# First graph half in one fp32 product, other load order, and a sigmoid at the start: a graph network with four LSTM levels on one core

## The chip, the cores and the metric

The kernel runs on one core of one Trainium2 chip. The metric is device time in microseconds (us), the median of several executions; lower is better.

## The reference

The input `x` is 128 graphs of 128 nodes (positions) with 128 features, in fp32; `adj` is a 128x128 matrix.

```
h = relu(adj @ (x @ Wg0 + bg0));  h = relu(adj @ (h @ Wg1 + bg1))        # per graph
for p in 1..4:                       # level p: windows of p neighbouring positions
    g = x_t @ Wih[p].T + h_t @ Whh[p].T + bias   # p steps of an LSTM over the window
    c = sigmoid(f)*c + sigmoid(i)*tanh(gg);  h_t = sigmoid(o)*tanh(c)
    h[:, last position of each window] = h_t
x = layernorm(x + h)
x = layernorm(x + diag/upper/lower parts of adj applied to x @ W[0..2] + bias)
```

## The kernel before

The 128 graphs are worked through as eight chunks of 16. Each engine (SP queue, PE, ACT, DVE, POOL) executes a list of tokens, written out by hand in `ORDER`, strictly in that order; a token `kind/chunk.what:banks` is a handful of instructions, and the digits behind the colon are the PSUM banks (0 to 7) it writes. Tokens wait for each other through semaphores; the helper `free(j)` (L1031) makes PE wait until the last reader of the bank of its j-th result is done (`reader`, L388, says who that is).

The graph part is done in halves of eight graphs (1024 columns, two banks, two "quads" of four graphs). For chunk c and half s, in order of dependence:

- `gz` (PE, L1108): eight products of 128 columns, x times adj, in fp32. Each is recorded as two instructions, so a half is a row "x16". `gy` and `gk` are of the same form.
- `ez` (ACT, L668): copies the two banks as rounded fp32r into `z_hi`; `zl` (DVE, L835): the remainder `z_lo`.
- `gh` (PE, L1097 to L1099): times Wg0, for each bank three fp32r products (`hi*hi`, `hi*lo`, `lo*hi`) of 512 columns. It waits for `zl` and for `wg` (DVE, L782, L784), which splits Wg0.
- `eh` (DVE, L848): relu and bias to `h1`; `gy` (PE): times Wg1; `ey` (DVE, L848): bias to `y`, an fp32 tile of 128x1024; `gk` (PE): times adj; `ek` (ACT, L678) and `el` (DVE, L856): relu, and split in `h2_hi`, `h2_lo`.

`b0`, `b1` (PE, L1045, L1054), `bb`, `bc` (DVE, L750, L758) make the biases of the graph part; `gb` (DVE, L764 to L768) splits the weights of LSTM level 1; `wh/.p` (ACT, L662, two instructions) and `wl/.p` (DVE, L776, two) split those of level p = 2, 3, 4 from the tile `room`; `wc` (DVE, L790 to L796) prepares the last layer's.

The LSTM: `x/c.psu` (PE, L1134 to L1136) is the product of the inputs for level p, step s, unit u, three products of 512 columns per gate; `r` the recurrent one; `act/...g|i|f|o` (ACT, L702) the gates; `ig`, `fc`, `c` (DVE) the cell; `th` (ACT, L711) its tanh; `hm` (DVE, L909), `hc`, `h` the output and its split. `x/0.100` is the first LSTM product of all. Level-1 gates of unit 102 write over the tile that unit 100 used, so `act/0.102g` waits for `hm/0.100`.

Loads are all issued by SP (L584 for weights, L594 and L596 for `xg`, the input of a half, L602 for `xt`). `xg/1.s` waits until PE has read the half `gz/0.s` that it overwrites, and the loads behind it in the list wait with it. PE begins with eight products on zeros (L1026) that only raise the clock.

Of the kernel before, what the change touches and what calls it, by code (L numbers as in the profile page):

```python
# [10 lines left out]
QUAD = 4  # L11
# [26 lines left out]
        ld/.adj xf/0.0 xg/0.0 xg/0.1 ld/.bg ld/.w ld/.l1 ld/.2 xg/1.0 xg/1.1 ld/.3 ld/.4 ld/.post xt/0. xg/2.0  # L38
# [5 lines left out]
        gz/0.0:01 b0/.:2 b1/.:3 gh/0.0:01 gz/0.1:23 gy/0.0:01 gh/0.1:23 gk/0.0:01 gy/0.1:23 gz/1.0:45 gk/0.1:23  # L44
# [43 lines left out]
        ez/0.0 wh/.2 ez/0.1 wh/.3 ek/0.0 wh/.4 ez/1.0 ek/0.1 act/0.100g act/0.100i act/0.100o ez/1.1 th/0.100  # L88
# [97 lines left out]
        fc/1.310 c/1.310 hm/1.310 hc/1.310 h/1.310 ig/1.311 fc/1.311 c/1.311 hm/1.311 ig/0.420 hc/1.311 fc/0.420
        h/1.311 c/0.420 ig/1.320 hm/0.420 fc/1.320 hc/0.420 c/1.320 h/0.420 hm/1.320 ig/1.321 hc/1.320 fc/1.321
        h/1.320 c/1.321 hm/1.321 hc/1.321 h/1.321 ig/0.430 fc/0.430 c/0.430 c/1.400 h/0.430 u/0.88 hm/1.400 uh/0.88
        hc/1.400 ul/0.88 h/1.400 u/0.08 zl/3.0 uh/0.08 eh/2.1 ul/0.08 ig/1.410 fc/1.410 c/2.100 c/1.410 ey/2.1
        hm/1.410 hm/2.100 hc/1.410 hc/2.100 h/1.410 h/2.100 c/2.101 rr/0.44 el/2.1 hm/2.101 hc/2.101 ig/1.420  # L190
        h/2.101 fc/1.420 c/1.420 c/2.102 hm/1.420 hm/2.102 hc/1.420 hc/2.102 h/1.420 h/2.102 c/2.103 hm/2.103
        hc/2.103 h/2.103 ig/1.430 fc/1.430 c/1.430 c/2.201 h/1.430 u/1.88 c/2.200 u/1.08 eh/3.0 uh/1.08 vv/0.44
        ul/1.08 rr/0.04 ey/3.0 ss/0.44 zl/3.1 hm/2.200 hm/2.201 hc/2.200 hc/2.201 h/2.200 h/2.201 rr/0.c4 el/3.0
        vv/0.04 o/0.44 ss/0.04 eh/3.1 zl/4.0 o/0.04 c/3.100 hm/3.100 hc/3.100 h/3.100 ig/2.211 fc/2.211 c/2.211
        c/3.101 hm/2.211 hc/2.211 h/2.211 hm/3.101 hc/3.101 h/3.101 ig/2.210 fc/2.210 c/2.210 ey/3.1 hm/2.210 eh/4.0
        hc/2.210 uh/1.88 h/2.210 ul/1.88 rr/0.84 el/3.1 zl/4.1 c/2.301 vv/0.c4 ss/0.c4 hm/2.301 c/2.300 hc/2.301
        h/2.301 hm/2.300 o/0.c4 hc/2.300 c/3.103 h/2.300 hm/3.103 hc/3.103 ig/2.311 h/3.103 fc/2.311 c/2.311
# [233 lines left out]
def build(nc, x, xt_all, adj_t, w_ih, w_hh, b_ih, b_hh, wg0, bg0, wg1, bg1, w_l1, b_l1, out):  # L431
# [3 lines left out]
    with ctx:  # L435
# [586 lines left out]
        def _(pe):  # L1022
# [5 lines left out]
            for token in TOKENS["PE"]:  # L1028
# [36 lines left out]
                elif kind in ("gz", "gh", "gy", "gk"):  # L1065
# [12 lines left out]
                    elif kind == "gh":  # L1078
# [3 lines left out]
                        if at := fresh("wg0_made", ("wg", None, "")):  # L1082
                            pe.wait_ge(S["wg0_made"], at)
# [128 lines left out]
```

## Time and profile before

| | us |
|---|---|
| runs: median (lowest to highest of 3) | 723.76 (722.54 to 723.99) |
| the profiled execution's own time | 721.19 |
| its span, first to last instruction | 719.3 |
| PE / DVE / ACT / POOL busy | 706.8 / 604.6 / 538.4 / 101.8 |

The span is what the trace shows; the profiled execution's time is 1.9 us longer, and the runs' median 4.5 us longer than the span. In a timeline row the first number is the start in us from the span's start, the second how long the instruction (or a merged run of them, "x16") was busy. Matmuls overlap, so the time that one costs is the distance between starts, not its duration.

### The profile page before, as it was taken

How to read it: one execution, taken by the hardware profiler on the slowest of the kernel's cores; microseconds unless marked ns; L12 is line 12 of the kernel's file. 1: busy time of each engine (PE TensorE's matmuls, PEld its weight loads, DVE VectorE, ACT ScalarE, POOL GpSimd, SP SyncE). 2: the span in 40 equal slices, each digit the busy share in tenths (PEclk: the TensorE clock that was granted, in tenths of full speed). 3: DMA queues.
4: the chain of work that ended last, by engine and by line, in shares of the span. 5: the costliest groups of instructions: out<-in, count | busy, mean ns of one | idle time of the engine just before them, and what ended most of it. 6: DMA issues, size and time to landing. Idle time of an engine off the chain costs nothing.

```text
span 719.3 us, 10625 instructions
## 1 busy us (share of the span) xinstructions
PE 706.8 (98%) x3774; PEld 459.0 (64%) x3774; DVE 604.6 (84%) x1206; ACT 538.4 (75%) x1200; POOL 101.8 (14%) x110
## 2 busy tenths in 40 slices
PE   7999999999999999999999999999999999999996
PEld 5886755575767656785577555766785555655563
DVE  4799888798989887798889897799698988779896
ACT  2676786769777787759749876867787978687995
POOL 1000000000111010013101010231202310022465
PEclk9999999999999999999999999999999999999998
DMA  6501000020112000021010000120010001000302
GB/s 192 178 31 31 1 1 1 0 89 1 31 59 88 1 31 1 0 55 58 36 30 0 30 1 1 43 81 25 30 59 1 30 30 60 1 31 3 115 29 88
DMA packets 8836, 28.27 MB, mean 39 GB/s; under 512 B 1232, under 2 KB 2640, under 8 KB 7760
## 3 DMA queue, kind: packets, MB, share of 16 engines
q1 hardware_dynamic: 8784, 27.61, 11.2%
q8 instruction: 29, 0.48, 0.3%
q14 instruction: 23, 0.19, 0.1%
HBM read 19.22 MB, written 8.39 MB: 38 GB/s over the span
## 4 chain that ended last, share of the span: by engine, by line
PE 93%; ACT 4%; POOL 1%; DMA 1%; DVE 1%; issue 1%; POOLq 0%; SPq 0%; ACTq 0%
PE ps L1134 14%; PE ps L1135 14%; PE ps L1136 14%; PE ps L1108 11%; PE ps L1148 7%; PE ps L1149 7%; PE ps L1150 7%; PE ps L1161 3%; PE ps L1163 3%; PE ps L1173 3%; PE ps L1174 3%; PE ps L1162 2%; ACT room L735 2%; PE ps L1097 1%; PE ps L1099 1%; PE ps L1098 1%
## 5 line engine op out<-in xcount | busy, mean ns | idle before, releaser
L702 ACT ACTIVATE gate<-ps,gate_bias 128x512 f32<-128x512 f32 (+1 forms) x504 | 294.1, 645 | 66.6 <-PE ps L1150 56.6
L1134 PE MATMUL ps<-h_hi,wih_hi 128*128 128x512 f16 (+1 forms) x408 | 142.1, 348 | 0.0
L1135 PE MATMUL ps<-h_lo,wih_hi 128*128 128x512 f16 (+1 forms) x408 | 141.8, 348 | 0.0
L1136 PE MATMUL ps<-h_hi,wih_lo 128*128 128x512 f16 (+1 forms) x408 | 141.8, 348 | 0.0
L640 POOL TENSOR_TENSOR rstd<-ssq,minus_half 128x2 f32<-128x2 f32 x64 | 59.3, 942 | 485.1 <-ACT junk_act L719 484.8
L711 ACT ACTIVATE gate<-cell 128x512 f32<-128x512 f32 (+1 forms) x144 | 83.9, 589 | 42.6 <-DVE cell L893 27.6
L1148 PE MATMUL ps<-prev_hi,whh_hi 128*128 128x512 f16 (+1 forms) x288 | 99.8, 347 | 0.0
L1149 PE MATMUL ps<-prev_lo,whh_hi 128*128 128x512 f16 (+1 forms) x288 | 99.8, 347 | 0.0
L1150 PE MATMUL ps<-prev_hi,whh_lo 128*128 128x512 f16 (+1 forms) x288 | 99.8, 347 | 0.0
L735 ACT ACTIVATE room<-ps,rstd 128x384 f32<-128x384 f32 x128 | 77.0, 601 | 15.0 <-POOL rstd L640 14.8
L1134 PEld LDWEIGHTS ps<-h_hi,wih_hi 128*128 128x128 f16 x408 | 39.9, 98 | 39.9 <-issue 6.9
L865 DVE TENSOR_TENSOR gate<-gate 128x512 f32<-128x512 f32 (+1 forms) x72 | 43.7, 607 | 24.8 <-ACT gate L702 24.6
L909 DVE TENSOR_TENSOR h<-gate 128x512 f32<-128x512 f32 (+1 forms) x72 | 46.2, 648 | 20.8 <-ACT gate L711 20.3
L1161 PE MATMUL ps<-wl_hi,u_hi 128*128 128x512 f32 x128 | 61.7, 482 | 0.8 <-ACT room L737 0.5
L1136 PEld LDWEIGHTS ps<-h_hi,wih_lo 128*128 128x128 f16 x408 | 39.9, 98 | 35.2
L1135 PEld LDWEIGHTS ps<-h_lo,wih_hi 128*128 128x128 f16 x408 | 40.0, 98 | 34.8 <-issue 3.8
L649 POOL TENSOR_TENSOR rstd<-ssq,minus_half 128x4 f32<-128x4 f32 (+1 forms) x34 | 41.0, 1206 | 127.4 <-DVE ssq L1007 127.4
L719 ACT ACTIVATE junk_act<-ps,root_eps 128x128 bf16<-128x128 f32 x128 | 48.0, 393 | 11.0 <-PE ps L1163 10.7
L879 DVE TENSOR_TENSOR cell<-gate 128x512 f32<-128x512 f32 (+1 forms) x72 | 46.1, 646 | 9.3 <-ACT gate L702 9.2
L909 DVE TENSOR_TENSOR gate<-gate 128x512 f32<-128x512 f32 (+1 forms) x72 | 43.4, 606 | 11.5 <-ACT gate L711 11.2
L1163 PE MATMUL ps<-wl_hi,u_lo 128*128 128x512 f32 x128 | 50.3, 393 | 0.0
L737 ACT ACTIVATE room<-ps,rstd 127x128 f32<-127x128 f32 x128 | 50.2, 392 | 0.0
(94 smaller groups left out, 1268.7 us busy)
## 6 DMA issues: line engine op xcount, KB each, us to landing
xt<-x_lanes SPq DMA_DIRECT2D x8, 1024.0 KB, 4.8
xg<-x SPq DMA_DIRECT2D x15, 512.0 KB, 3.7
out<-v SPq DMA_DIRECT2D x14, 512.0 KB, 2.6
room<-w_ih SPq DMA_DIRECT2D x4, 256.0 KB, 4.4
room<-w_hh SPq DMA_DIRECT2D x3, 256.0 KB, 5.4
xg<-x SPq DMA_DIRECT2D x2, 256.0 KB, 3.5
out<-v SPq DMA_DIRECT2D x2, 256.0 KB, 2.2
out<-v SPq DMA_DIRECT2D x4, 128.0 KB, 1.7
```

The costliest lines, as they stand in the source:

```text
L702: nc.scalar.activation(gate[c % STREAMS][slot_of(unit)][:, g, 0:w], ps[:, BANKS["x", c, unit][j], 0:w], ACT.Tanh if g == GG else ACT.Sigmo ...
L711: nc.scalar.activation(gate[c % STREAMS][slot_of(what)][:, GG, 0:w], cell[c % STREAMS][cell_of(what)][:, 0:w], ACT.Tanh).then_inc(S["tanh_ ...
L735: nc.scalar.activation(gs[:, slot, b % QUAD, 0:3, :].rearrange("t k d -> t (k d)"), sums[:, 0:3 * D], ACT.Copy, scale=rstd1[:, b:b + 1])
L909: nc.vector.tensor_tensor(out=new, in0=shaped(mine[:, GO, :], what), in1=shaped(mine[:, GG, :], what), op=ALU.mult).then_inc(S["h_new"], 1)
L1108: last = nc.tensor.matmul(gcn_bank(token)[:, j, :], src[:, j, :], by[:, :], start=True, stop=True)
L1134: nc.tensor.matmul(o, w_hi[:, g, :], x_hi, start=True, stop=False)
L1135: nc.tensor.matmul(o, w_hi[:, g, :], x_lo, start=False, stop=False)
L1136: last = nc.tensor.matmul(o, w_lo[:, g, :], x_hi, start=False, stop=s == 0)
L1148: nc.tensor.matmul(o, w_hi[:, g, :], x_hi, start=False, stop=False)
L1149: nc.tensor.matmul(o, w_hi[:, g, :], x_lo, start=False, stop=False)
L1150: nc.tensor.matmul(o, w_lo[:, g, :], x_hi, start=False, stop=True).then_inc(S["gates"], 1)
L1161: nc.tensor.matmul(ps[:, bank, :], u_hi[:, b, :], hi, start=True, stop=False)
```

## The change

It touches only what runs ahead of the first LSTM product, `x/0.100`, and a few tokens of the other engines near it; behind it the orders are the same. In four parts:

1. The first half of chunk 0 is no longer split. In place of `ez/0.0` and `zl/0.0`, ACT copies its two quads one by one, in fp32, into the tile `y` (`zf/0.0`, `zf/0.1`; the first when `gz/0.0` has done its fourth graph, by a new semaphore). `gh/0.0` is then one fp32 product of 512 columns per bank, `wg0_sb` times `y`, and waits no more for `wg` or `zl`. It still waits at its start for both banks to be free, so for both `zf`.
2. PE: `gh/0.0` ahead of `b1`; `gz/0.1` goes to banks 4 and 5 rather than 2 and 3.
3. SP: `bg` and `w` ahead of `xg/0.1`; `ld/.3` ahead of `xg/1.1`.
4. ACT: a sigmoid of one column first of all. `wh/.2` behind `ez/0.1`, `wh/.3` behind `ez/1.0`, `wh/.4` behind `ek/0.1`. DVE: `wg` first, `zl/0.0` gone, `wl/.2`, `wl/.3` and `wl/.4` each later.

The heads of the orders up to where they agree again:

```
SP   - adj xf/0.0 xg/0.0 xg/0.1 bg w l1 2 xg/1.0 xg/1.1 3 4
     + adj xf/0.0 xg/0.0 bg w xg/0.1 l1 2 xg/1.0 3 xg/1.1 4
PE   - gz/0.0:01 b0/.:2 b1/.:3 gh/0.0:01 gz/0.1:23
     + gz/0.0:01 b0/.:2 gh/0.0:01 b1/.:3 gz/0.1:45
     (both then gy/0.0 gh/0.1 gk/0.0 gy/0.1 gz/1.0:45 gk/0.1 x/0.100:670 gh/1.0 gz/1.1 x/0.102 x/0.101:045 x/0.103:230 gy/1.0:45 ...)
ACT  - ez/0.0 wh/.2 ez/0.1 wh/.3 ek/0.0 wh/.4 ez/1.0 ek/0.1 act/0.100g
     + zf/0.0 zf/0.1 ez/0.1 wh/.2 ek/0.0 ez/1.0 wh/.3 ek/0.1 wh/.4 act/0.100g
DVE  - bb zl/0.0 bc wg gb eh/0.0 wl/.2 zl/0.1 ey/0.0 eh/0.1 wl/.3 ey/0.1 el/0.0 wc
       zl/1.0 el/0.1 wl/.4 eh/1.0 c/0.100 zl/1.1 hm/0.100
     + wg bb eh/0.0 bc gb zl/0.1 ey/0.0 eh/0.1 wl/.2 el/0.0 ey/0.1 zl/1.0 wc
       el/0.1 wl/.3 eh/1.0 c/0.100 wl/.4 zl/1.1 hm/0.100
```

And the code:

```diff
+    if token == ("gz", 0, "0"):
+        return ("zf", 0, str(j)), "zf_ready"
...
         def _(act):
             fresh = counter()
+            act.wait_ge(masks_made, 3)
+            nc.scalar.activation(ssq1[:, 0:1], root_eps[:, 0:1], ACT.Sigmoid)
...
+                elif kind == "zf":
+                    q = int(what)
+                    if q == 0:
+                        act.wait_ge(first_quad, 1)
+                    elif at := fresh("gcn_sums", ("gz", 0, "0")):
+                        act.wait_ge(S["gcn_sums"], at)
+                    nc.scalar.activation(y[:, q * QUAD:(q + 1) * QUAD, :],
+                                         gcn_bank(("gz", 0, "0"))[:, q * QUAD:(q + 1) * QUAD, :],
+                                         ACT.Copy).then_inc(S["zf_ready"], 1)
...
-                        if at := fresh("wg0_made", ("wg", None, "")):
-                            pe.wait_ge(S["wg0_made"], at)
-                        if at := fresh("z_lo_ready", ("zl", c, what)):
-                            pe.wait_ge(S["z_lo_ready"], at)
+                        if (c, half) != (0, 0):
+                            if at := fresh("wg0_made", ("wg", None, "")):
+                                pe.wait_ge(S["wg0_made"], at)
+                            if at := fresh("z_lo_ready", ("zl", c, what)):
+                                pe.wait_ge(S["z_lo_ready"], at)
...
                         for k, bank in enumerate(BANKS[token]):
                             some = slice(k * QUAD, (k + 1) * QUAD)
+                            if (c, half) == (0, 0):
+                                if at := fresh("zf_ready", ("zf", 0, str(k))):
+                                    pe.wait_ge(S["zf_ready"], at)
+                                last = nc.tensor.matmul(ps[:, bank, :], wg0_sb[:, :], y[:, some, :], start=True, stop=True)
+                                continue
...
+                            if kind == "gz" and (c, half, j) == (0, 0, QUAD - 1):
+                                last.then_inc(first_quad, 1)
```

## Rows read from the trace of the kernel before

**Rows 1.** Busy time by stretch: window, length, PE, PEld, DVE, ACT, POOL; granted clock.
```profile
26.00:60.00 34.00, 34.00 (x192) 25.71 (x192) 30.57 (x50) 24.64 (x38) 0.00 (x0) 1.00 0.12 37
...
60.00:700.00 640.00, 639.17 (x3406) 407.66 (x3404) 547.45 (x1085) 493.49 (x1113) 89.63 (x87) 1.00 0.09 30
...
700.00:719.30 19.30, 12.22 (x45) 8.12 (x43) 12.49 (x50) 11.71 (x40) 10.36 (x12) 0.83 0.22 82
```

**Rows 2.** The chain that ended last, 11 to 27 us: start, us, what.
```profile
14.91 5.45 DMA room<-w_hh
```

**Rows 3.** Timeline of PE: start, us, instruction, in brackets idle before it.
```profile
10.62 0.47 PE L1097 MATMUL ps<-z_hi,wg_hi 128*128 128x512 f32 x1 [1.50 <-DVE wg_lo L784]
...
12.08 1.95 PE L1108 MATMUL ps<-adj_sb,xg 128*128 128x128 f32 x16
...
17.91 1.95 PE L1108 MATMUL ps<-adj_sb,y 128*128 128x128 f32 x16
...
19.69 1.95 PE L1108 MATMUL ps<-wg_sb,h 128*128 128x128 f32 x16
...
21.48 1.95 PE L1108 MATMUL ps<-adj_sb,xg 128*128 128x128 f32 x16
...
24.05 2.05 PE L1108 MATMUL ps<-adj_sb,y 128*128 128x128 f32 x16 [0.62 <-DVE y L848]
...
25.86 0.48 PE L1134 MATMUL ps<-h_hi,w_hi 128*128 128x512 f32 x1
```

**Rows 4.** Timeline of PE, 37 to 43 us.
```profile
37.48 1.95 PE L1108 MATMUL ps<-wg_sb,h 128*128 128x128 f32 x16
...
40.65 0.81 PE L1062 MATMUL ps<-wl_sb,centre 128*128 128x384 f32 x2
...
41.30 1.95 PE L1108 MATMUL ps<-adj_sb,y 128*128 128x128 f32 x16
```

**Rows 5.** Timeline of ACT.
```profile
7.53 1.02 ACT L668 ACTIVATE z_hi<-ps 128x1024 fp32r<-128x1024 f32 x1 [5.47 <-PE ps L1108]
...
14.06 1.02 ACT L668 ACTIVATE z_hi<-ps 128x1024 fp32r<-128x1024 f32 x1 [1.50 <-PE ps L1108]
...
21.44 1.00 ACT L678 ACTIVATE h_hi<-ps 128x1024 fp32r<-128x1024 f32 x1
...
22.37 0.63 ACT L662 ACTIVATE wih_hi<-room 128x512 f16<-128x512 f32 x1
...
23.46 1.02 ACT L668 ACTIVATE z_hi<-ps 128x1024 fp32r<-128x1024 f32 x1
...
27.76 1.28 ACT L702 ACT_TABLE_LOAD   x1
...
34.18 3.00 ACT L702 ACTIVATE gate<-ps,gate_bias 128x512 f32<-128x512 f32 x5 [1.26 <-PE ps L1136]
```

**Rows 6.** Timeline of DVE.
```profile
9.73 0.28 DVE L758 TENSOR_TENSOR bias<-ps,bg_rows 128x128 f32<-128x128 f32 x1
...
10.93 0.69 DVE L768 TENSOR_TENSOR w_lo<-room,w_hi 128x512 fp32r<-128x512 f32 x1
...
22.78 1.22 DVE L848 TENSOR_TENSOR y<-ps,bias 128x1024 f32<-128x1024 f32 x1
...
23.91 1.21 DVE L856 SCALAR_TENSOR_TENSOR h_lo<-ps,h_hi 128x1024 fp32r<-128x1024 f32 x1
...
26.30 1.22 DVE L835 TENSOR_TENSOR z_lo<-ps,z_hi 128x1024 fp32r<-128x1024 f32 x1
...
29.77 1.22 DVE L848 TENSOR_TENSOR h<-ps,neg_bias 128x1024 f32<-128x1024 f32 x1
...
33.58 0.68 DVE L909 TENSOR_TENSOR h<-gate 128x512 f32<-128x512 f32 x1
```

**Rows 7.** Tile `xg`, its DMAs from issue to landing.
```profile
DMA to landing us min/median/max: 3.4/3.6/5.1
```

**Rows 8.** The same of the tile `room`.
```profile
DMA to landing us min/median/max: 3.3/5.0/6.5
```

More of the change, by code:

```diff
@@ L37 @@
     "SP": """
-        ld/.adj xf/0.0 xg/0.0 xg/0.1 ld/.bg ld/.w ld/.l1 ld/.2 xg/1.0 xg/1.1 ld/.3 ld/.4 ld/.post xt/0. xg/2.0
+        ld/.adj xf/0.0 xg/0.0 ld/.bg ld/.w xg/0.1 ld/.l1 ld/.2 xg/1.0 ld/.3 xg/1.1 ld/.4 ld/.post xt/0. xg/2.0
         xg/2.1 xg/3.0 xg/3.1 xg/4.0 xt/1. xg/4.1 xg/5.0 st/0.08 xg/5.1 xt/2. st/0.88 xg/6.0 xg/6.1 st/1.08 xt/3.
@@ L43 @@
     "PE": """
-        gz/0.0:01 b0/.:2 b1/.:3 gh/0.0:01 gz/0.1:23 gy/0.0:01 gh/0.1:23 gk/0.0:01 gy/0.1:23 gz/1.0:45 gk/0.1:23
+        gz/0.0:01 b0/.:2 gh/0.0:01 b1/.:3 gz/0.1:45 gy/0.0:01 gh/0.1:23 gk/0.0:01 gy/0.1:23 gz/1.0:45 gk/0.1:23
         x/0.100:670 gh/1.0:45 gz/1.1:23 x/0.102:167 x/0.101:045 x/0.103:230 gy/1.0:45 gh/1.1:67 wp/.:1 gk/1.0:45
@@ L87 @@
     "ACT": """
-        ez/0.0 wh/.2 ez/0.1 wh/.3 ek/0.0 wh/.4 ez/1.0 ek/0.1 act/0.100g act/0.100i act/0.100o ez/1.1 th/0.100
+        zf/0.0 zf/0.1 ez/0.1 wh/.2 ek/0.0 ez/1.0 wh/.3 ek/0.1 wh/.4 act/0.100g act/0.100i act/0.100o ez/1.1 th/0.100
         act/0.101g act/0.102g act/0.101i act/0.102i act/0.101o act/0.102o th/0.101 th/0.102 act/0.103g act/0.103i
@@ L251 @@
+        u/7.44 vv/6.04 o/6.44 rr/6.c4 ss/6.04 uh/7.44 uh/7.84 ul/7.44 ul/7.84 vv/6.c4 o/6.04 ss/6.c4 rr/6.84 u/7.c4
+        uh/7.c4 vv/6.84 ul/7.c4 o/6.c4 rr/7.44 ss/6.84 vv/7.44 ss/7.44 o/6.84 rr/7.04 o/7.44 vv/7.04 ss/7.04 rr/7.c2
+        rr/7.e2 o/7.04 vv/7.c2 ss/7.c2 vv/7.e2 ss/7.e2 rr/7.a2 o/7.c2 vv/7.a2 rr/7.82 ss/7.a2 o/7.e2 vv/7.82 ss/7.82
+        o/7.a2 o/7.82
     """,
@@ L504, in build @@
         warm_made = ctx.enter_context(nc.semaphore("warm_made"))
+        first_quad = ctx.enter_context(nc.semaphore("first_quad"))
         def counter():
@@ L662, in _ @@
                         nc.scalar.activation(hi, w, ACT.Copy, scale=WSCALE).then_inc(S["w_hi_made"], 1)
+                elif kind == "zf":
[7 more added lines that the diff above has]
+                                         ACT.Copy).then_inc(S["zf_ready"], 1)
                 elif kind == "ez":
                     half = int(what)
-                    if at := fresh("gcn_sums", ("gz", c, what), *([("gh", *half_before(c, half))] if c or half else [])):
+                    if at := fresh("gcn_sums", ("gz", c, what), *([("gh", *half_before(c, half))] if c else [])):
                         act.wait_ge(S["gcn_sums"], at)
@@ L830, in _ @@
                         dve.wait_ge(S["z_ready"], at)
-                    if c or half:
+                    if c:
                         if at := fresh("gcn_sums", ("gh", *half_before(c, half))):
```

150 lines of the change are left out of this document (73 added, 77 removed), and 2 rows, old and new, of the table n.

## The prediction

> **What bounds the kernel now.** I read the busy time by stretch first. From 26 us to 60 us PE is busy 34.00 of 34.00 us, and 639.17 of 640.00 us up to 700 [rows 1]: once the first LSTM product has started, PE is the bound and hardly ever waits. So the end moves by as much as `x/0.100` moves, provided that ACT and DVE keep up. `x/0.100` starts at 25.86 [rows 3], and the question is what sets that start.
>
> The chain of waits answers it: 5.45 us of it are the DMA of level 3's weights, issued at 14.91 [rows 2]. SP holds that load back behind `xg/1.1`, which waits for `gz/0.1`; and `wh/.3` stands in ACT's list in front of `ek/0.0`, so the graph part waits for LSTM weights that it doesn't use. `ek/0.0` runs at 21.44 [rows 5], although its product `gk/0.0` started at 17.91 [rows 3] and such a product is readable 1.98 us after its start (`gz/0.1` at 12.08 [rows 3], `ez/0.1` at 14.06 [rows 5]). `ey/0.1` then runs only at 22.78 [rows 6], and PE, idle, gets `gk/0.1` at 24.05 [rows 3]. Ahead of that the timeline of PE shows a second hole: 1.50 us of idle before `gh/0.0` at 10.62, ended by the split of Wg0 [rows 3].
>
> **Part 1 and 2, the unsplit half.** `gz/0.0` is unchanged; ACT could read it whole at 7.53 [rows 5]. `zf/0.0` is done by then (its four graphs end about half-way). `zf/0.1` copies 512 columns: the nearest rows are 1.02 us for 1024 columns [rows 5] as the upper end and 0.60 (3.00 for five gates of 512, [rows 5]) as the lower; I take 0.65, so it ends at 8.18, and `gh/0.0` starts at 8.24 with 0.06 of hand-over. Its price isn't in the trace. The nearest is the fp32 product of 384 columns: 41.30 - 40.65 = 0.65 us [rows 4], which is 0.87 for 512 and 1.73 for both banks, against 12.08 - 10.62 = 1.46 for six fp32r products [rows 3]. Lower end 1.46, if it costs no more than what it replaces; upper end 3.46, twice my value, if the slower TensorE clock of the first microseconds still held. I take 1.73: `gh/0.0` is over at 9.97. `b1` behind it costs one 128-column product, 1.79/8 = 0.22 (21.48 - 19.69 = 1.79 for eight, [rows 3]). `gz/0.1` starts at 10.19 instead of 12.08: **1.89 us earlier**. The removed `ez/0.0`, `zl/0.0` and `wg` were exactly what stood in the hole; `wg` now runs first on DVE, while `gz/0.0` is on PE.
>
> The Trainium skill (FP8 and Floating Point Precision, TensorE Precision Notes) says that true fp32 takes four passes through the array. By that rule and a pass of 1.46/6 the two products would be 1.95 us, and everything below 0.22 less gain. The row of 384 columns says 1.73, and nothing in what follows uses the rule.
>
> Is anything late at 10.19? `bb` needs 0.5 us after `b0` and is over near 8.5. `xg/0.1` is now issued at about 4.1 instead of 2.2; with the longest time to landing of its tile, 5.1 [rows 7], it is there at 9.2. `bg` and `w` go ahead of these 512 KB and can only land sooner. DVE: `eh/0.0` at about 10.24, then `bc` and `gb`, which with `wg` took from 9.73 to 11.62 [rows 6]; without `wg` (some 0.46) that ends at about 12.8, ahead of `zl/0.1` at 15.12 - 1.89 = 13.23. Up to `gk/0.0` all is then PE, ACT and DVE in the same alternation and 1.89 earlier: `gk/0.0` at 16.02, `gy/0.1` at 17.80, `gz/1.0` at 19.59. Banks 4 and 5 for `gz/0.1` are free and remove the wait for the biases' readers.
>
> **Part 3 and 4, the weights out of the way.** `ek/0.0` can start when `gk/0.0` is readable: 16.02 + 1.98 = 18.00. In front of it stands `wh/.2` only, whose data had landed by 11.4 in the kernel before and which now runs at 13.2. With 1.00 for `ek/0.0` [rows 5] and 0.05 hand-over `el/0.0` starts at 19.05 (DVE is free: `eh/0.1` at 16.22, 1.13 and 1.21 for `wl/.2`, so 18.56). The distance between two such 1024-column operations is 23.91 - 22.78 = 1.13 [rows 6], so `ey/0.1` starts at 20.18 (its product is readable at 17.80 + 1.98 = 19.78). In the kernel before it was 22.78: **2.60 us earlier**. `gk/0.1` follows 1.27 behind (24.05 - 22.78), at 21.45; PE is free at 19.59 + 1.79 = 21.38, so this just fits, and `x/0.100` starts at 25.86 - 2.60 = 23.26.
>
> **Do ACT and DVE keep up?** ACT: `ez/1.0` at 21.57 to 22.59, `wh/.3` 1.09 (23.46 - 22.37, [rows 5]), `ek/0.1` at 23.6 to 24.6, `wh/.4`, which the kernel before had hidden in idle time, to 25.7. Only then comes `act/0.100g`, which could have started at 24.5: 1.2 us of delay. But the first of all sigmoids now brings in its table in idle time, and the load of 1.28 us at 27.76 [rows 5] goes. The third gate ends at 27.5, 2.8 earlier than before, so ACT is not late. If both loads stayed, it would end at 28.8, still 1.5 earlier. DVE from 22.64: `zl/1.0` 1.13, `wc` 1.26 (26.30 - 23.91 - 1.13), `el/0.1` 1.13, `wl/.3` 1.21 (29.77 - 26.30 - 2 x 1.13), `eh/1.0` 1.13, `c/0.100` 0.65, `wl/.4` 1.21, `zl/1.1` 1.13, then `hm/0.100` of 0.68 [rows 6]. The sum is 22.64 + 8.85 = 31.49, end 32.17. Before it ended at 34.26 [rows 6], so here DVE is only 2.09 earlier, because `wl/.4` is now queued between `c/0.100` and `zl/1.1`. Who waits for it? `act/0.102g`, second of the gates that start at 34.18 [rows 5], so at 34.77; 2.60 earlier is 32.17. It just fits. Behind it lies a second cushion: the fifth gate ends at 37.18 (34.18 + 3.00, [rows 5]), and `gy/1.0`, which needs its bank, starts at 37.48 [rows 4]: 0.30. I cost this at nothing.
>
> Weights: `ld/.3` is issued near 8.5; with 6.5 at the longest [rows 8] it lands at 15, needed at 22.6. `ld/.4` is issued near 13 and lands by 19.5, needed at 24.6. Behind them in SP's list `post`, `xt/0` and `xg/2.0` are all sooner than before, as are the later stores. POOL's list is untouched.
>
> **Sum.** -1.89 (unsplit half) - 0.71 (weights out of the chain) = -2.60 us. The span goes from 719.30 to 716.7, the profiled execution from 721.19 to 718.6. The median of the runs lies 2.57 above the profiled execution, which I leave as it is: 723.76 - 2.60 = **721.2 us**, 0.36% faster.
>
> **Rivals.**
> A. *DVE's queue gives a part back.* Eight DVE tokens stand without a pause from 22.64 to 32.17. If they take 0.9 longer (a landing, a slower access beside ACT), the cushion of 0.30 is used up and 0.6 is lost: gain 2.0, 721.8. For it: no slack at all in my sum; against: each duration is a row of the same instruction.
> B. *The fp32 product runs at the slower clock*, in executions where the clock rises later: 3.46 instead of 1.73 costs 1.7, gain 0.9, 722.9. Against: in this trace `gz/0.0` already ended at full rate.
> C. *Nothing comes of it*: the stretch after 26 us absorbs the gain, or the weights weren't the bound: 723.8. Against it stand the 0.83 us of PE idle in 640 [rows 1]: there is no later wait in which 2.6 us could vanish.
> D. *Slower: TensorE's clock falls in the graph part.* Between `gz/0.1` and `x/0.100` lie six products of 1.79 and one `gh` of 1.46, 12.2 us of PE work. Each microsecond of it at 1.2 GHz costs one more; from 2.6 us on the change is a loss, and all of it would be +12.2 - 2.6 = 733.4. Against: PE idled 1.50 us [rows 3] with no fall of the clock behind it (eight products in 1.79 before and after), and the new order leaves holes of 0.7 at most. The Trainium skill (TensorE: Matmul & The Clock Gate, HAM oscillation) says that idle gaps bring the clock down; by that rule fewer gaps are no danger, and the trace agrees.
> E. *Slower: `wh/.4` stalls ACT.* It is now in front of the first gates; if `ld/.4` landed behind 27.5 instead of 19.5, everything would be later than before. A late landing of 8 us has no counterpart in the rows.
>
> **How the numbers follow.** Forecast (gain 2.2 to 3.0) 0.72; A 0.10; B 0.05; C 0.07; D 0.03; E 0.03. This kernel's measurement can tell about 0.2%, 1.45 us (its three runs spread by as much). The upper side of the gain: `zf` at 0.60 and `gh/0.0` at 1.46 give 0.3 more. The end adds a scatter: the clock is granted at 0.83 on average in the last 19.3 us [rows 1], and where it falls in the tail can shift by some tenths. So the range goes from 720.0 (2.9 gained, 0.9 of scatter) to 722.8 (A, and B nearly), with C, D, E and half of B left out. Faster: 0.72 and most of A, 0.79; same: C, B and some of A, 0.15; slower: D and E, 0.06.
>
> **What would show it.** In the profile after: `gh/0.0` as four fp32 instructions of 128x512 in some 1.7 us from 8.2; `gz/0.1` at 10.2; `ek/0.0` at 18.0; `x/0.100` at 23.3; one table load in all, ahead of the first copy; `hm/0.100` ending at 32.2 and no wait of PE from there to 700. I am wrong if `x/0.100` starts at 23.3 and the span is not shorter by as much (then C or A), or if ACT waits for `room` in front of `act/0.100g`.

## The result and the profile after

| | kernel before | kernel after |
|---|---|---|
| median of the runs | 723.12 us (722.54 to 723.99, 5 runs) | 719.56 us (719.43 to 720.09, 5 runs) |
| ratio | | 0.9949, 95% interval 0.9930 to 0.9968 |
| profiled execution | 721.19 us | 720.09 us |
| its span | 719.3 us | 718.1 us |

The change makes the kernel 0.51% faster, 3.56 us by the medians. The forecast was 721.2 us, 0.36% faster, with 720.0 as the low end: the sign was right, the gain was more than the range allowed. The two profiled executions differ by 1.1 us only, so the first thing to learn here is that one execution of each kernel doesn't carry the answer.

Timeline of PE, kernel after (start, duration, engine, line, operation, in brackets the idle time before it and what ended it). These lines answer to [rows 3]:

```profile
8.52 1.95 PE L1115 MATMUL ps<-y,wg_sb 128*128 128x512 f32 x4 [0.51 <-ACT y L674]
10.31 0.39 PE L1068 MATMUL ps<-wg_sb,bias 128*128 128x128 f32 x2
10.53 1.95 PE L1128 MATMUL ps<-adj_sb,xg 128*128 128x128 f32 x16
...
16.39 1.95 PE L1128 MATMUL ps<-adj_sb,y 128*128 128x128 f32 x16
...
21.84 2.05 PE L1128 MATMUL ps<-adj_sb,y 128*128 128x128 f32 x16
23.64 0.48 PE L1156 MATMUL ps<-h_hi,w_hi 128*128 128x512 f32 x1
```

`gh/0.0` is four fp32 instructions now, 10.31 - 8.52 = 1.79 us long, with 0.51 of idle before it instead of 1.50. `gz/0.1` starts 1.55 earlier, `x/0.100` 25.86 - 23.64 = 2.22 earlier.

Timeline of ACT, kernel after, beside [rows 5]:

```profile
0.78 1.28 ACT L659 ACT_TABLE_LOAD   x1 [0.78 <-PEq L1225]
...
18.37 1.02 ACT L692 ACTIVATE h_hi<-ps 128x1024 fp32r<-128x1024 f32 x1 [3.79 <-PE ps L1128]
...
25.89 1.83 ACT L716 ACTIVATE gate<-ps,gate_bias 128x512 f32<-128x512 f32 x3
```

`ek/0.0` itself now waits for PE, and no `wh` token that waits for a transfer stands ahead of it. There is one table load, in idle time. Timeline of DVE, kernel after, beside [rows 6]:

```profile
19.43 1.23 DVE L870 SCALAR_TENSOR_TENSOR h_lo<-ps,h_hi 128x1024 fp32r<-128x1024 f32 x1 [0.42 <-ACT h_hi L692]
20.57 1.22 DVE L862 TENSOR_TENSOR y<-ps,bias 128x1024 f32<-128x1024 f32 x1
...
31.80 0.68 DVE L923 TENSOR_TENSOR h<-gate 128x512 f32<-128x512 f32 x1
```

Busy time by stretch, kernel after (the columns are those of [rows 1]):

```profile
26.00:60.00 34.00, 34.00 (x195) 25.84 (x195) 31.84 (x53) 24.43 (x40) 0.00 (x0) 1.00 0.11 32
60.00:700.00 640.00, 638.27 (x3393) 405.57 (x3393) 545.56 (x1082) 491.24 (x1110) 91.75 (x87) 1.00 0.09 30
700.00:718.10 18.10, 11.02 (x44) 7.55 (x43) 12.44 (x50) 11.37 (x40) 10.01 (x12) 0.97 0.24 87
```

In the 640 us PE is idle for 1.73 us instead of 0.83. By the starts of the instructions the lead over the kernel before, 2.2 us from `x/0.100` on, shrinks to 0.43 in one place, between 306 and 319 us; the idle time shows less of this than the starts do, since a matmul's end is modelled later than the next one's start. The waits of PE show where (instruction that waits, what it waited for, sum, times, longest):

```profile
PE ps L1183 <- ACT room L751: 0.5, 1, 0.5
PE ps L1156 <- ACT room L751: 0.5, 1, 0.5
PE ps L1183 <- DVE u_lo L985: 0.3, 1, 0.3
PE ps L1128 <- DVE h L862: 0.2, 1, 0.2
```

The wait of `L1156` at 307.53 and that of 0.2 at 316.63 go back to one small GpSimd instruction, `ra/1.02` (the reciprocal root of 128x2 sums). Here it took 3.05 us, the next line is that of the kernel before, with 1.26, and ACT waits for it. Timelines of GpSimd, after and then before:

```profile
303.55 3.05 POOL L643 TENSOR_TENSOR rstd<-ssq,minus_half 128x2 f32<-128x2 f32 x1 [34.26 <-ACT junk_act L733]
```

```profile
305.75 1.26 POOL L640 TENSOR_TENSOR rstd<-ssq,minus_half 128x2 f32<-128x2 f32 x1 [34.26 <-ACT junk_act L719]
```

Timelines of ACT and of DVE around it, kernel after:

```profile
306.63 0.58 ACT L749 ACTIVATE room<-ps,rstd 128x384 f32<-128x384 f32 x1 [2.58 <-POOL rstd L643]
```

```profile
303.57 0.69 DVE L972 CAST u_hi<-xt 128x1024 fp32r<-128x1024 f32 x1
304.17 0.50 DVE L950 TENSOR_TENSOR prev_lo<-gate,prev_hi 128x336 f16<-128x336 f32 x1
304.59 1.22 DVE L985 TENSOR_TENSOR u_lo<-xt,u_hi 128x1024 fp32r<-128x1024 f32 x1
305.72 0.34 DVE L935 CAST h_hi<-h 128x336 f16<-128x336 f32 x1
308.24 0.75 DVE L1001 SCALAR_TENSOR_TENSOR v<-room,adj_diag 128x512 f32<-128x512 f32 x1 [2.18 <-ACT room L751]
```

Here `ra/1.02` starts 0.02 us before `uh/2.08`, the first of four DVE instructions without a pause, and ends 0.54 us behind the last of them (306.60 against 306.06). In the kernel before the same four follow it, and it ends 0.55 us behind the first. At the other end, PE's last products ran at the full clock in the profiled execution of after (granted 0.97 in the last stretch, 0.83 in [rows 1]), worth about 0.8 us. The 0.8 is what is left when the other two are taken from the difference of the spans: 719.3 - 718.1 = 1.2 = 2.2 - 1.8 + 0.8.

So two questions were open. Why do the medians differ by 3.6 us where the heads of the traces differ by 2.2? And does the change cause the long `ra/1.02`?

### The profile page after: what moved, and what is told of

Read it like the earlier page. It is cut to its first block, busy times and chain, and to the rows that moved or that the text cites. A ratio compares the mean times of both kernels' runs of the same rounds, so it can differ in the third digit from the quotient of the medians.

```text
span 718.1 us, 10619 instructions
## 1 busy us (share of the span) xinstructions
PE 706.9 (98%) x3772; PEld 458.2 (64%) x3772; DVE 603.7 (84%) x1205; ACT 536.9 (75%) x1201; POOL 103.6 (14%) x110
## 4 chain that ended last, share of the span: by engine, by line
PE 91%; ACT 5%; DVE 2%; POOL 1%; issue 0%; POOLq 0%; ACTq 0%
PE ps L1156 13%; PE ps L1158 13%; PE ps L1157 13%; PE ps L1128 11%; PE ps L1170 7%; PE ps L1172 7%; PE ps L1171 7%; PE ps L1183 3%; PE ps L1185 3%; PE ps L1195 3%; PE ps L1196 3%; PE ps L1184 2%; ACT room L749 2%; POOL rstd L643 1%; ACT room L751 1%; ACT junk_act L733 1%
## 5 line engine op out<-in xcount | busy, mean ns | idle before, releaser
L1156 PE MATMUL ps<-h_hi,wih_hi 128*128 128x512 f16 (+1 forms) x408 | 142.1, 348 | 0.6 <-ACT room L751 0.5
L643 POOL TENSOR_TENSOR rstd<-ssq,minus_half 128x2 f32<-128x2 f32 x64 | 61.5, 979 | 483.4 <-ACT junk_act L733 483.2
L1156 PEld LDWEIGHTS ps<-h_hi,wih_hi 128*128 128x128 f16 x408 | 39.9, 98 | 41.1 <-issue 6.9
```

Of the source, the lines that this page charges most:

```text
L1156: nc.tensor.matmul(o, w_hi[:, g, :], x_hi, start=True, stop=False)
```

## The experiments

The experiments ran in four sets, each on one chip and beside executions of the kernel before on that chip; a ratio is to those. A start of `x/0.100` is from the profiled execution of each.

### Repeats, and the two halves of the change alone

**again_before, again_after.** The two kernels unchanged, profiled a second time.

> The kernel before, unchanged, to see what differs between executions of one program. Theory H (head plus scatter): x/0.100 starts at 25.3 to 25.9 us, and what is left of the spread of 1.5 us between its runs comes from two things behind it: when TensorE's clock rises at the start and whether it has fallen before the last products (0.8 us in the tail), and single long pow instructions on GpSimd (3.05 us instead of 1.26 cost the changed kernel 1.76 us at 303 us). Then PE tokens keep a constant distance from x/0.100 except at such places, and some GpSimd instruction of this trace is over 1 us longer than in the other trace, or the clock columns of its slower runs are lower. Rival R (chip to chip or run to run rate): PE tokens drift apart evenly over 700 us, with no such places. Median 723.1 under both.

> The changed kernel, unchanged. Theory H: x/0.100 at 23.3 to 23.7 us; the long pow at 303 us is an accident of that one execution, so ra/1.02 takes 1.3 us here, no PE wait appears there, and the span is near 717.4 or below. Rival S (systematic): the change has moved that pow onto something else that is busy at the time, so it is again 3 us long and PE again loses 1.8 us between 305 and 319 us. Median 719.6 under both; under H its distance to the kernel before (3.6) is 2.2 to 2.6 from the head and the rest from the tail's clock and such accidents in the kernel before.

Before: 721.78 us, ratio 0.9993 (0.9977 to 1.0009), `x/0.100` at 25.93. After: 719.67 us, 0.9957 (0.9941 to 0.9974), and `x/0.100` at 23.06, so 2.87 apart this time. `ra/1.02` of the kernel after, timeline of GpSimd:

```profile
302.96 3.05 POOL L643 TENSOR_TENSOR rstd<-ssq,minus_half 128x2 f32<-128x2 f32 x1 [34.26 <-ACT junk_act L733]
```

Twice long in after, twice 1.26 in before: until here it looked like an effect of the change. The kernel before beside these two and the next two has a median of 723.01.

**half_only.** Only the unsplit half, with its order of PE and `wg` first on DVE: SP's order and the places of the `wh` and `wl` tokens of before, no sigmoid. The diff is against the kernel after, cut to ACT's and DVE's heads (of DVE the new order alone).

```diff
 ACT
-    zf/0.0 zf/0.1 ez/0.1 wh/.2 ek/0.0 ez/1.0 wh/.3 ek/0.1 wh/.4
+    zf/0.0 zf/0.1 wh/.2 ez/0.1 wh/.3 ek/0.0 wh/.4 ez/1.0 ek/0.1
 DVE
+    wg bb eh/0.0 bc gb wl/.2 zl/0.1 ey/0.0 eh/0.1 wl/.3 ey/0.1 el/0.0 wc
+    zl/1.0 el/0.1 wl/.4 eh/1.0 c/0.100 zl/1.1
```

> Only the unsplit half with its PE order (no sigmoid at the start, loads and weight tokens where they were). Theory H (the two steps add): gz/0.1 starts near 10.4 instead of 12.1, and as the load of level 3 waits for it, that load, ek/0.0 and x/0.100 move with it by 1.5 to 1.9 us; median 721.4. Rival L (the weights alone are the bound): x/0.100 hardly moves, under 0.5 us, median 722.8.

720.27 us, 0.9958 (0.9943 to 0.9973), 1.1 below its forecast. `gz/0.1` at 10.71 (1.37 earlier than in the first trace of before), but `x/0.100` at 24.94, only 0.92 earlier. Timelines of DVE and then of PE, half_only:

```profile
13.25 0.68 DVE L784 SCALAR_TENSOR_TENSOR wih_lo<-room,wih_hi 128x512 f16<-128x512 f32 x1
...
14.45 1.22 DVE L843 TENSOR_TENSOR z_lo<-ps,z_hi 128x1024 fp32r<-128x1024 f32 x1
```

```profile
15.82 0.47 PE L1111 MATMUL ps<-z_hi,wg_hi 128*128 128x512 f32 x1 [1.37 <-DVE z_lo L843]
```

`wl/.2` stands ahead of `zl/0.1`, and `gh/0.1` waits 1.37 us for it, where the kernel after waits 0.68 at the same place: a part of the gain of the first step is lost 4 us later if the LSTM weights stay where they were.

**orders_only.** The other half: split as before (the banks and the order of PE too), with the sigmoid, the loads in after's order and the `wh` and `wl` tokens moved. The diff is against the kernel after.

```diff
 ACT
-    zf/0.0 zf/0.1 ez/0.1 wh/.2 ek/0.0 ez/1.0 wh/.3 ek/0.1 wh/.4
+    ez/0.0 ez/0.1 wh/.2 ek/0.0 ez/1.0 wh/.3 ek/0.1 wh/.4
 DVE
+    bb zl/0.0 bc wg gb eh/0.0 zl/0.1 ey/0.0 eh/0.1 wl/.2 el/0.0 ey/0.1
+    zl/1.0 wc el/0.1 wl/.3 eh/1.0 c/0.100 wl/.4 zl/1.1
```

> The half still split, but the load order, the sigmoid and the moved wh and wl tokens as in the changed kernel. Theory H: gz/0.1 stays at 12.1; ek/0.0 follows gk/0.0 at once (19.9 instead of 21.4), ey/0.1 starts 0.7 us earlier, x/0.100 at 25.1 to 25.2; median 722.4. Rival L: x/0.100 moves by 2 us or more, median 721.

719.52 us, 0.9966 (0.9947 to 0.9985), against 722.4 forecast; `x/0.100` at 24.75, 1.11 earlier. `gz/0.1` was to stay at 12.1 and came at 11.69: `gz/0.0` ended at 7.10 instead of 7.50, and `b0` could follow at once (6.94), since `bg` is loaded ahead of `xg/0.1`. In again_before `gz/0.0` ended at 7.21, `b0` waited for `bg` until 7.90, and `gz/0.1` started at 12.29 only. Timelines of ACT and of DVE, orders_only:

```profile
19.48 1.02 ACT L676 ACTIVATE h_hi<-ps 128x1024 fp32r<-128x1024 f32 x1 [3.75 <-PE ps L1106]
```

```profile
21.67 1.21 DVE L846 TENSOR_TENSOR y<-ps,bias 128x1024 f32<-128x1024 f32 x1
```

In the traces the halves give 0.92 + 1.11 = 2.03, the whole gave 2.22 and 2.87: each half works, and neither is the whole. The runs say something else: orders_only's median, 719.52, is that of the whole (719.67 beside it). Its profiled execution had the short `ra/1.02` of 1.26 us, as half_only's had, so from `x/0.100` to the end it took 717.3 - 24.75 = 692.6 us, and again_after 717.9 - 23.06 = 694.8: what the whole gains ahead of `x/0.100` it gives back behind it, 1.8 of it at `ra/1.02`. And three of orders_only's 12 runs took 722.85 to 725.31 where the other nine took 718.81 to 719.63; it is the one of the two that still has the hole before `gh/0.0` (1.76 us in its trace).

### What the sigmoid, the first product and the GpSimd instruction are worth

**after_nosig.** After, without the first sigmoid.

```diff
-            act.wait_ge(masks_made, 3)
-            nc.scalar.activation(ssq1[:, 0:1], root_eps[:, 0:1], ACT.Sigmoid)
```

> The changed kernel without the sigmoid at the start. Theory H (the table load is off the bound): the load comes back behind act/0.100g (about 26.6 us) and moves act/0.100i and o by 1.3 us, c/0.100 by 0.3 at most; x/0.102 waits for none of them, so PE keeps its starts up to 35 us; median as the changed kernel, 719.6. Rival T (ACT and DVE have no room left, as hm/0.100 is already only 1.77 us earlier than before): the 1.3 us reach act/0.102g and gy/1.0, PE waits 0.5 to 1.3 us near 36 us, median 720.3.

719.40 us, 0.9948 (0.9928 to 0.9968), like after (0.9949 and 0.9957); the kernel before beside this set has 722.78. Timeline of ACT, after_nosig:

```profile
25.71 1.28 ACT L714 ACT_TABLE_LOAD   x1
27.00 1.26 ACT L714 ACTIVATE gate<-ps,gate_bias 128x512 f32<-128x512 f32 x2
```

The load is back in front of the gates, 1.28 us, and PE waits for nothing in 22 to 400 us. The sigmoid is worth nothing that shows; the cushion behind ACT is real. `ra/1.02` took 1.26 us in this trace, so the kernel after has both lengths too.

**quads.** `gh/0.0` waits for each copied quad of `z` by itself, not for both.

```diff
-                    free(1)
+                    if token != ("gh", 0, "0"):
+                        free(1)
...
+                                free(k)
```

> The changed kernel, but gh/0.0 asks for each bank just before the product that writes it, so its first product needs only the first quad's copy. Theory H (the head is one chain from gz/0.0 on): the first product starts right behind b0, gz/0.1 and x/0.100 start 0.5 to 0.8 us earlier at the same rise of the clock; median 719.0. Rival T: DVE is the bound between 22 and 32 us, PE then waits for it near 35 us and half of this is lost.

718.72 us, 0.9939 (0.9916 to 0.9963). Timeline of PE, quads:

```profile
7.33 1.88 PE L1117 MATMUL ps<-y,wg_sb 128*128 128x512 f32 x4
9.27 1.95 PE L1130 MATMUL ps<-adj_sb,xg 128*128 128x128 f32 x16
```

The idle time before `gh/0.0` is gone (`x/0.100` at 22.41), and `ra/1.02` was long again. The runs are 0.3 below the 719.0 of the forecast, but their interval overlaps that of after_nosig, so the half microsecond stands on the trace alone.

**pow_first.** Tests whether `ra/1.02` is long because DVE's `uh/2.08` and its followers start beside it: DVE now waits for it.

```diff
+                    if (c, what) == (2, "08"):
+                        if at := fresh("rstd1_ready", ("ra", 1, "02")):
+                            dve.wait_ge(S["rstd1_ready"], at)
```

> The changed kernel with one wait more on DVE: uh/2.08 starts only when the GpSimd pow ra/1.02 is done. In both traces of the changed kernel that pow starts 0.02 us before uh/2.08, takes 3.05 us and ends 0.54 us behind the last of four DVE instructions in a row; in four other traces it is over after 1.26 us. Theory P (the two engines exclude each other there): ra/1.02 takes 0.7 us, ev/1.1 isn't late, PE has no wait between 300 and 320 us and keeps its whole 2.2 to 2.6 us up to there; median 717.9 (1.8 less). Rival D (the pow is slow by itself, by its data or code): it still takes 3 us and DVE is now late as well; median 720 or more.

718.29 us (717.9 forecast), 0.9933 (0.9911 to 0.9955), span 716.2. Timelines of GpSimd and of DVE, pow_first:

```profile
302.58 0.69 POOL L643 TENSOR_TENSOR rstd<-ssq,minus_half 128x2 f32<-128x2 f32 x1 [34.26 <-ACT junk_act L733]
```

```profile
303.31 0.69 DVE L975 CAST u_hi<-xt 128x1024 fp32r<-128x1024 f32 x1 [0.62 <-POOL rstd L643]
```

The instruction takes 0.69 us when DVE stands still beside it, and the waits of PE at that place are gone. That DVE holds it up is shown. By the medians this is worth 1.1 us against after_nosig, whose interval overlaps.

**all_three.** Quads and pow_first together, `wh/.4` behind `act/0.100o`, and `wl/.4` behind `c/0.102`.

```diff
 ACT
-    ... ek/0.1 wh/.4 act/0.100g act/0.100i act/0.100o ez/1.1
+    ... ek/0.1 act/0.100g act/0.100i act/0.100o wh/.4 ez/1.1
```

> quads and pow_first together, and wh/.4 behind act/0.100o, wl/.4 behind c/0.102. Under H and P the two gains add: median 719.6 - 0.6 - 1.8 = 717.2, x/0.100 near 22.9, hm/0.100 1.2 us earlier than in the changed kernel, no PE wait ahead of 690 us. If PE waits anyway near 36 us the cushions there were not wl/.4's doing.

717.78 us (717.2 forecast), 0.9929 (0.9906 to 0.9952), span 714.3, `x/0.100` at 21.44. Its `gz/0.0` ended at 6.31, the earliest of all traces, so not all of that start is the edits'. Waits of PE from 22 to 690 us, all of them:

```profile
PE ps L1184 <- ACT room L747: 0.6, 1, 0.6
PE ps L1184 <- DVE u_lo L984: 0.3, 1, 0.3
```

### Three more profiles of the kernel before

The kernel before, unchanged, profiled three times more, to see what its slower executions do that the profiled one didn't.

> The kernel before, one look. Its two traces so far are both of executions near 721.3 us, while half of its runs took 722.7 us or more. Theory W (waits behind a GpSimd pow): a trace of a run above 722.5 us shows PE losing 1 to 2 us in one or two places where a pow instruction is 1 us or more longer than in the other traces. Theory C (clock): it shows instead the same token starts up to 700 us and a later rise or an earlier fall of the granted clock. If this run is near 721.3 us it shows neither.

> As look1: another execution of the kernel before. W: the extra time of a slower one sits in steps of 1 to 2 us behind a long pow; C: at the two ends, by the clock.

> As look1: a third execution of the kernel before. W: steps behind a long pow; C: the clock at the ends.

They took 723.07, 724.03 and 724.27 us; `x/0.100` started at 26.24, 27.57 and 27.98, and `ra/1.02` was long in all three. Timeline of GpSimd, look2:

```profile
307.46 3.04 POOL L640 TENSOR_TENSOR rstd<-ssq,minus_half 128x2 f32<-128x2 f32 x1 [34.27 <-ACT junk_act L719]
```

So it happens without the change. Whether the change makes it more frequent is not shown. These three and the execution beside them (724.41) are slower than nearly all of the 27 runs of the kernel before in the last set on the same chip (median 722.31, highest 723.99), so three long ones in five traces are no rate for the runs. Timeline of PE, look2:

```profile
7.44 0.49 PE L1045 MATMUL ps<-adj_sb,bg_rows 128*128 128x128 f32 x2 [0.75 <-DMA bg_rows<-bg]
...
10.39 0.47 PE L1097 MATMUL ps<-z_hi,wg_hi 128*128 128x512 f32 x1 [1.33 <-DVE wg_lo L784]
...
11.48 0.63 PE L1098 MATMUL ps<-z_lo,wg_hi 128*128 128x512 f32 x1
...
12.33 3.08 PE L1108 MATMUL ps<-adj_sb,xg 128*128 128x128 f32 x16
...
27.57 0.48 PE L1134 MATMUL ps<-h_hi,w_hi 128*128 128x512 f32 x1
```

`gz/0.0` ended at 6.96, 6.69 and 6.53 in the three, earlier than the 7.50 of the first trace. Nothing came of it: in look2 `b0` stood waiting for the biases' rows (0.75 us), `b1` for DVE (0.67, as in every trace of before) and `gh/0.0` for `wg` (1.33), and behind these holes the clock fell. In look3 the first hole was 1.64 and the clock fell too; in look1 it was 0.87 and the clock didn't fall. Busy time by stretch of look2:

```profile
7.00:11.00 4.00, 1.56 (x7) 1.15 (x8) 2.97 (x9) 0.75 (x1) 0.00 (x0) 1.00 0.85 248
11.00:15.00 4.00, 4.00 (x19) 3.65 (x18) 2.75 (x4) 1.15 (x2) 0.00 (x0) 0.57 0.15 58
```

and the same two of the kernel before as first profiled:

```profile
7.00:11.00 4.00, 1.83 (x11) 1.27 (x10) 2.83 (x9) 1.02 (x1) 0.00 (x0) 1.00 0.92 255
11.00:15.00 4.00, 4.00 (x33) 3.78 (x32) 3.04 (x4) 2.09 (x3) 0.00 (x0) 1.00 0.13 52
```

PE is busy all 4 us in both, with 19 instructions against 33; the granted clock is 0.57, nearly all of it on the lower level (1.2 GHz). `gz/0.1` took 3.08 us instead of 1.95.

### Mending the kernel before in these two places

**before_pow**: the wait of pow_first in the kernel before. **before_fill**: five products on zeros into an unused bank behind `b1`, so that PE has no long hole ahead of `gh/0.0` (the holes before `b0` and `b1` stay). **before_both**: the two together. **all_three_again**: all_three, beside them.

```diff
+                    for _ in range(5):
+                        nc.tensor.matmul(ps[:, 5, :], warm[:, 0:128], warm[:, :], start=True, stop=True)
```

> The kernel before, with DVE's uh/2.08 waiting for the GpSimd pow ra/1.02 and nothing else changed. In three of five traces of the kernel before that pow took 3.05 us and PE lost 1.77 us between 305 and 319 us. Theory P (part of the kernel before's time is this coin-toss): ra/1.02 takes 0.7 us, no PE wait near 310 us, median lower by 0.6 x 1.77 = 1.1 us; executions above 723 us stay where the clock falls in the head. Rival: the long pow is a companion of slow executions and not their cause; then the median stays at 722.9.

> The kernel before with five products on zeros behind b1, 1.1 us of PE work into a bank nobody uses then, inside the idle 1.5 us ahead of gh/0.0; the output is the same. Theory G (the idle before gh/0.0 lets TensorE's clock fall in executions where the clock rose near 4.4 us, and that costs the kernel before 1.7 us there): no trace or run with a fall ahead of 26 us, x/0.100 at 25.9 to 26.3 always, the slowest runs (724 to 727) are gone, and the median is lower by 0.4 to 0.8. Rival: the fall has nothing to do with that idle time; the distribution is unchanged, runs above 724 included.

> Both of these in the kernel before. If P and G are the whole of its scatter: runs from 719.5 to 722, median near 721.3, which is the profiled execution that the prediction started from; the distance of the changed kernel to it is then the head alone less its own long pow.

> all_three once more, on the same chip as these: the changed kernel with banks asked for one by one, the pow ahead of uh/2.08 and the level-4 weight tokens in idle time. Median 717.8, at least 3.5 us under before_both's 721.3: 2.2 to 3.1 of the head, 0.6 of the quads, 0.4 of the level-4 tokens.

| kernel | median us | ratio to before (95%) | runs | `x/0.100` |
|---|---|---|---|---|
| before, on this chip | 722.31 | | 27, 720.78 to 723.99 | |
| before_pow | 721.77 | 0.9998 (0.9988 to 1.0009) | 11, 721.49 to 723.69 | 26.09 |
| before_fill | 721.36 | 0.9988 (0.9976 to 0.9999) | 11, 720.17 to 737.55 | 26.28 |
| before_both | 721.49 | 0.9985 (0.9976 to 0.9994) | 11, 720.38 to 721.98 | 25.89 |
| all_three_again | 718.65 | 0.9949 (0.9936 to 0.9961) | 5, 718.28 to 718.87 | 22.93 |

Timeline of PE, before_fill:

```profile
7.80 0.49 PE L1045 MATMUL ps<-adj_sb,bg_rows 128*128 128x128 f32 x2 [1.19 <-DMA bg_rows<-bg]
...
9.26 1.24 PE L1057 MATMUL ps<-prev_hi 128*128 128x512 f16 x5
...
10.75 0.47 PE L1099 MATMUL ps<-z_hi,wg_hi 128*128 128x512 f32 x1 [0.25 <-DVE wg_lo L784]
```

`gz/0.0` ended at 6.61 there, as in look2 and look3, and with the last hole down to 0.25 the clock didn't fall, though the first was 1.19. That is one trace.

The runs say more: each run's mean granted clock over its whole length was recorded. In the first trace of before it is 0.996, by a fall in the last microseconds alone [rows 1]. In the kernel before, 36 of 84 runs of the first, second and last set (again_before's with them) have 0.994 or less, so more time at the lower level than that one fall; where, a mean doesn't say. What fits is the fall of look2: their median is 723.1 us, that of the other 48 is 721.7, and `x/0.100` of look2 came 1.4 behind the median of the heads. Of the 57 runs of the kernels with the unsplit half none has so little, and of the 22 of before_fill and before_both only the run of 737.55 us (0.949; it counts in the table's median and not in the ratio, no trace of such a run exists, and its cause stays open). The count is a low one: look2 and look3 themselves have 0.997, since their clock hardly fell at the end. Without its 12 such runs the kernel before has 721.51 here instead of 722.31, 0.80 less, and before_both has 721.49.

GpSimd's part alone was forecast at 1.1 us. It gives 0.5 by the medians and its interval includes none; among the runs above 0.994 before_pow has 721.60, no less than the 721.51 of the kernel before. So a long `ra/1.02` seems rare in the runs of before. In the kernel after, the same wait gave 1.1 us. What it costs each of them on average is not settled.

all_three_again is 3.66 us below before here; all_three was 5.0 below in its own set (722.78 - 717.78). It was to be at least 3.5 below before_both and is 2.84 below; its `gz/0.0` ended at 7.80, the latest of all traces.

## Why the prediction was wrong

**Right: what bounds it.** `x/0.100` sets the end. From 26 to 60 us PE is busy 34.00 of 34.00 after as before.

**Right, nearly: the unsplit half, 1.89 forecast.** Measured in the trace 1.55. `zf/0.1` took 0.60 (forecast 0.65), `gh/0.0` 1.79 (forecast 1.73), and quads has 9.27 - 7.33 = 1.94 with `b1` in it, which the sum had at 1.95. The Trainium skill (FP8 and Floating Point Precision, TensorE Precision Notes) gives true fp32 four passes; the estimate of 1.95 for `gh/0.0` alone that the prediction took from that is further off than the row of 384 columns. What differs is `gz/0.0`, called unchanged: it ended at 7.79, not at 7.50. Busy time by stretch, before and then after, shows that its products came to full rate later:

```profile
5.00:6.30 1.30, 1.30 (x7) 1.30 (x7) 0.00 (x0) 0.00 (x0) 0.00 (x0) 1.00 1.01 353
6.30:7.10 0.80, 0.80 (x9) 0.80 (x8) 0.00 (x0) 0.00 (x0) 0.00 (x0) 1.00 1.02 344
```

```profile
6.30:7.10 0.80, 0.80 (x6) 0.80 (x5) 0.38 (x2) 0.47 (x1) 0.00 (x0) 1.00 1.01 404
7.10:8.00 0.90, 0.90 (x8) 0.72 (x7) 0.00 (x0) 0.30 (x2) 0.00 (x0) 1.00 1.12 218
```

In 6.30 to 7.10 before runs 9 instructions, after 6. That point moves from execution to execution of every kernel (`gz/0.0` ends between 6.31 and 7.80 in the 17 traces), so it is no effect of the change, and it takes 0.3 to 0.4 off the 2.60 in this pair of traces.

**Right: the weights out of the chain, 0.71 forecast.** 2.22 - 1.55 = 0.67 in the trace; `ek/0.0` at 18.37 waits for PE, `ey/0.1` follows `el/0.0` by 1.14 (forecast 1.13). orders_only gives 1.11 with its earlier `bg` in it. The interlock, which the sum didn't name, is half_only's: the first step's gain needs this one.

**Right: ACT and DVE keep up.** `hm/0.100` ended at 32.48 (forecast 32.17, and `x/0.100` itself was 0.38 behind forecast); no wait of PE up to 300 us; the table load is worth nothing either way. Rivals A, B and E didn't occur. Of rival C a part was seen: 1.8 us are lost behind `ra/1.02` in both traces of after. The prediction held that there is no later wait in which a gain could vanish, since the trace of before showed none; here there is one, though it comes without the change too. That the median still beat the forecast means that the part which was sized too small had to outweigh this loss as well.

**Wrong: the last line of the sum.** The step that failed reads: "The median of the runs lies 2.57 above the profiled execution, which I leave as it is". It took what one execution of the kernel before didn't show for something that both kernels share. It isn't, not all of it. Starts of `x/0.100` in all traces of the two kernels (those of before include before_pow, those of after after_nosig and pow_first, whose heads are the same up to there):

| | starts, us | median |
|---|---|---|
| before | 25.86 25.93 26.09 26.24 27.57 27.98 | 26.17 |
| after | 22.69 22.77 23.06 23.64 | 22.9 |

The difference is 3.2 by medians and 3.6 by means (26.61 - 23.04). That this is near the 3.56 of the runs is luck: three of the six traces of before are of executions of 723.07 us and more, and the long `ra/1.02` of after, 1.8 us, isn't in it. Without look2 and look3 the means are 3.0 apart, 26.03 and 23.04. The first trace of before is its fastest head of six, that of after its slowest of four: the one pair is the extreme on both sides. The cause is in look2 and look3. In them the full rate comes early. The kernel after turns that into an earlier `x/0.100` (22.77 and 22.69 where `gz/0.0` ended at 6.57 and 6.82); the kernel before can't, because `b0` waits for `bg` and `gh/0.0` for `wg`, and the idle time then costs it the clock. I had valued the earlier `bg` and `w` loads at nothing ("can only land sooner"), and had weighed a fall of the clock (rival D) for the new kernel alone, arguing from one trace that a hole of 1.50 us has none behind it. Of six heads with this hole two have the fall. The Trainium skill (TensorE: Matmul & The Clock Gate, HAM oscillation) says that idle gaps bring the clock down. These two traces agree in that, but the gaps of which that section speaks are longer than any here (0.57 granted behind holes of 0.75, 0.67 and 1.33 us in look2), so it would not have forecast this fall.

By experiment, before_fill and before_both take away the fall and most of the scatter and give back 0.8 us together; the mean clocks of the runs (0.994 or less in 36 of 84 of before, in none of 57 with the unsplit half) point the same way without a trace. Of the 1.64 us between 721.2 and 719.56, 0.64 is that the median of before is now 723.12, not 723.76; from 723.12 the same 2.60 gives 720.52, and 0.96 is left. The falls are worth about that much, if those of the runs are the one that look2 shows: without the runs at 0.994 or less the median of before drops by 0.80 us in the last set, and by 1.11 beside again_after (723.01 to 721.90). So the step that failed had the falls at nothing, and they measured 0.8 to 1.1 us. That falls behind these holes make the kernel before lose time which its first profile didn't show is shown by look2, look3 and the runs of before_both. Not shown is the rest of the balance: how the other differences (heads 3.0 instead of 2.6 apart, a long `ra/1.02` more often in after perhaps, the clock at the end) cancel to about nothing.

## What to carry to other kernels

A forecast that subtracts from the median of the runs must ask what the profiled execution lacks: if it lies well below the median, look in it for holes at which a slower execution would lose more, and ask whether the change closes them. Take two or more profiles of each kernel before a head of some 25 us is compared to tenths. The hole of PE before `gh/0.0` cost its own length, 1.3 to 1.5 us, in four executions, and some 1.5 us more in two others, because the clock fell behind it. The mean granted clock of every run, next to its time, shows whether such a loss occurs in runs that nobody profiled. And a small instruction of an engine that is almost idle can give back in the middle what was gained at the start.

## What the runs showed of the hardware that was not expected

A GpSimd power of 128x2 numbers takes 0.69 us alone, 1.26 or 3.05 when it starts 0.01 to 0.02 us ahead of a chain of DVE instructions, with the same kernel on either side: it is long in 3 of 5 traces of before, in both of after and in quads, and short in the other six of the 12 traces without the wait (among them after_nosig, half_only and orders_only). When short it ends 0.55 us behind the first of the chain, when long 0.54 us behind the fourth. The Trainium skill (SBUF — State Buffer, SBUF: two separate sides) calls the port pair that both share an exclusive lock between GpSimd and certain DVE instructions: whichever starts first gets it for the whole instruction and the other fully blocks. The trace agrees in that the end comes a fixed 0.54 or 0.55 us behind a DVE instruction, as behind a full block; it differs in who loses, since by the records GpSimd's instruction had started first. What decides between 1.26 and 3.05 stays open.

In these traces the granted clock reads 1.00 in the first 8 us, also where PE gets 6 instructions into 0.80 us instead of 9. There the count of instructions in a stretch shows the rate, the clock's column doesn't.
